# Gated delta rule and expert layer on eight cores: weight-side normalisation, earlier gate loads, and a new order of the end

## The edit

- Input: xs (twice-normalised input) is made by VectorE from the input with one scale `rboth`; ScalarE's eight copies go. TensorE turns xs first and xn later.
- Gates: the gate matrix is turned and copied before the last decay sums, stored at once, and its spread loads wait for the last `pairs` job. The first four products come ahead of the key columns on VectorE.
- Downs: 0 to 3 stand among the merges, 4 and 5 around the first solve, 6 to 12 in the loop, 13 to 17 behind it.
- Second norm: mean and gain are folded into W2 (`w2c`), bias into a row (`bias2`). TensorE turns the residual `x2` itself, multiplies it by `w2c` with tokens as rows, and VectorE applies scale and bias afterwards (`scale_and_bias`); gelu then gives rows that need no turning back.
- Order of the end: the last `move` stands ahead of the first output projection, `out_mean(3)` ahead of `out_turn(2)`.

```diff
 ROUTED = [n for n, (hf, m) in enumerate(STEPS) if m]
-PRODUCTS_AT = [[10], [11], [12], [13], [14], [15], [16], [17]]
-DOWNS_AT = [[0, 1], [2], [3], [4], [5], [6], [7], [8]]
+PRODUCTS_AT = [[10], [11], [12], [13], [14], [15, 16], [17], []]
+DOWNS_AT = [[6], [7], [8], [9], [10], [11], [12], []]
 GATES = BLKS - 1
...
         at_turned, ttb0, inv_turned, ttb = (sb(n, N) for n in ("at_turned", "ttb0", "inv_turned", "ttb"))
-        x2, h2, h2T, gelT = at_turned, ttb0, inv_turned, first[:, 0:N]
+        x2, pre, x2T, gel = at_turned, ttb0, inv_turned, ttb
         gdiag = sb("gdiag", N)
+        b2diag = bias2
         ogate = sb("ogate", 2 * N)
...
             sp.wait_ge(gate_stored, 16)
+            sp.wait_ge(*full_of("pairs", PARTS - 1))
             lines = gate_scr.rearrange("e t n -> (e t n)").rearrange("(e h k n) -> e h k n", e=2, h=2, k=2)
...
             for e in range(2):
-                sp.wait_ge(*copied("final", e))
+                sp.wait_ge(out_ready, e + 1)
                 sp.dma_start(out.rearrange("(s e p) d -> p s e d", e=2, p=P)[:, :, e, :],
...
             act.activation(rstd[:, :], lnw[:, :], ACT.Exp, scale=-0.5).then_inc(rstd_ready, 1)
-            for hf in range(2):
-                act.wait_ge(rstd_ready, 1)
-                for t in range(4 * hf, 4 * hf + 4):
-                    act.wait_ge(xn_ready, t + 1)
-                    ins = act.activation(tiles(xs)[:, t, :], tiles(xn[:, :])[:, t, :], ACT.Copy,
-                                         scale=rstd[:, TILES + t:TILES + t + 1])
-                ins.then_inc(xs_ready, 1)
             act.wait_ge(cst_loaded, 48)
...
             last_tap(2)
+            act.wait_ge(*full_of("gateT"))
+            act.activation(gateT[:, :], bank("gateT")[:, 0:P], ACT.Copy).then_inc(emptied("gateT"), 1)
             exp_of("fromst", fromst)
...
                 take_so(c)
+                if c == 3:
+                    take_yT(0)
                 if c + 2 < NC_SEQ:
...
             square_o(PARTS - 1)
-            take_yT(0)
-
-            def take_h2T(e):
-                act.wait_ge(*full_of("h2T", e))
-                act.activation(half(h2T[:, :], e), bank("h2T", e), ACT.Identity,
-                               scale=vecs[:, V_LN2G:V_LN2G + 1], bias=vecs[:, V_LN2B:V_LN2B + 1]) \
-                    .then_inc(emptied("h2T", e), 1)
-
-            def take_w2(e):
-                act.wait_ge(*full_of("w2", e))
-                act.activation(half(gelT, e), bank("w2", e), ACT.Gelu, bias=vecs[:, V_B2:V_B2 + 1]) \
-                    .then_inc(emptied("w2", e), 1)
-
-            take_h2T(0)
+
+            def take_x2T(e):
+                act.wait_ge(*full_of("x2T", e))
+                act.activation(half(x2T[:, :], e), bank("x2T", e), ACT.Copy).then_inc(emptied("x2T", e), 1)
+
+            def gelu2(e):
+                act.wait_ge(*copied("w2", e))
+                act.activation(half(gel[:, :], e), half(pre[:, :], e), ACT.Gelu).then_inc(gel_ready, 1)
+
+            take_x2T(0)
             take_yT(1)
-            take_w2(0)
-            take_h2T(1)
-            take_w2(1)
+            take_x2T(1)
+            gelu2(0)
+            gelu2(1)
...
             dve.wait_ge(rstd_ready, 1)
+            link(dve.tensor_tensor(rboth[:, :], rstd[:, 0:TILES], rstd[:, TILES:2 * TILES], ALU.mult))
+            for hf in range(2):
+                for t in range(4 * hf, 4 * hf + 4):
+                    ins = dve.tensor_scalar(tiles(xs)[:, t, :], tiles(xin[:, :])[:, t, :], mv3[:, t, 0:1],
+                                            rboth[:, t:t + 1], ALU.subtract, ALU.mult)
+                ins.then_inc(xs_ready, 1)
             for t in range(TILES):
...
             ins.then_inc(weights_scaled, 1)
+            dve.tensor_scalar(b2diag[:, :], ident, vecs[:, V_B2:V_B2 + 1], float(P), ALU.mult, ALU.mult)
+            dve.tensor_scalar(w2c[:, :], w2[:, :], vecs[:, V_LN2G:V_LN2G + 1], None, ALU.mult).then_inc(w2_scaled, 1)
             dve.wait_ge(exp_a_ready, 1)
...
+            for n in ROUTED[:4]:
+                product(n)
             f_col, e_col, end_col = (esums[:, k * NCH:(k + 1) * NCH] for k in range(3))
...
-            for n in ROUTED[:4]:
-                product(n)
             for q in range(PARTS):
...
             def add_ffn(hf):
+                if hf:
+                    dve.wait_ge(xres_ready, 2)
                 dve.wait_ge(*full_of("y", hf))
...
+            def take_weight_rows():
+
+                dve.wait_ge(w2_scaled, 1)
+                dve.wait_ge(*full_of("w2rows"))
+                dve.tensor_tensor(w2c[:, :], w2c[:, :], bank("w2rows")[:, 0:P], ALU.subtract)
+                dve.tensor_copy(bias2[:, :], bank("w2rows")[:, P:2 * P]).then_inc(emptied("w2rows"), 1)
+
...
+
+            def statistics(e):
+
...
-            def normalise2(e):
+            def scale_and_bias(e):
+
+                dve.wait_ge(*copied("w2rows"))
                 dve.wait_ge(rstd2_ready, e + 1)
-                m3 = t3(mv2[:, :], 2)
+                dve.wait_ge(*full_of("w2", e))
                 for n in range(4):
-                    ins = dve.tensor_scalar(tiles(h2[:, :])[:, 2 * n + e, :], tiles(x2[:, :])[:, 2 * n + e, :],
-                                            m3[:, 4 * e + n, 0:1], rstd2[:, 4 * e + n:4 * e + n + 1],
-                                            ALU.subtract, ALU.mult)
-                ins.then_inc(h2_ready, 1)
+                    to = slice((4 * e + n) * P, (4 * e + n + 1) * P)
+                    ins = dve.scalar_tensor_tensor(out=pre[:, to], in0=bank("w2", e)[:, n * P:(n + 1) * P],
+                                                   scalar=rstd2[:, 4 * e + n:4 * e + n + 1], in1=bias2[:, :],
+                                                   op0=ALU.mult, op1=ALU.add)
+                ins.then_inc(emptied("w2", e), 1)
             def sum_residuals(e):
-                for hf in range(2):
-                    dve.wait_ge(*copied("y", hf))
+                dve.wait_ge(*copied("y", 0))
                 xe = tiles(xin[:, :])[:, e::2, :]
...
             def output(e):
-                dve.wait_ge(xres_ready, e + 1)
-                dve.wait_ge(*full_of("final", e))
+                dve.wait_ge(*copied("y", 1))
+                dve.wait_ge(gel_ready, e + 1)
                 xe = tiles(xin[:, :])[:, e::2, :]
-                dve.tensor_tensor(xe, tiles(bank("final", e)), xe, ALU.add).then_inc(emptied("final", e), 1)
+                dve.tensor_tensor(xe, tiles(half(gel[:, :], e)), xe, ALU.add).then_inc(out_ready, 1)
...
             take_mq(0)
-            for c in range(NC_SEQ):
-                if c + 1 < NC_SEQ:
-                    take_mq(c + 1)
+            for c in range(NC_SEQ - 1):
+                take_mq(c + 1)
+                if c == 2:
+                    take_weight_rows()
+                if c == 6:
+                    out_mean(2)
                 for n in PRODUCTS_AT[c]:
                     product(n)
-                if c >= 2 and c % 2 == 0:
+                if c in (2, 4):
                     out_mean(c // 2 - 1)
-                if c >= 3 and c % 2:
+                if c in (3, 5):
                     out_turn((c - 3) // 2)
+            add_ffn(0)
+            residual(0)
             out_mean(3)
-            residual(0)
+            out_turn(2)
             out_turn(3)
-            normalise2(0)
-            add_ffn(0)
+            statistics(0)
+            sum_residuals(0)
             residual(1)
-            normalise2(1)
+            statistics(1)
+            scale_and_bias(0)
+            sum_residuals(1)
+            scale_and_bias(1)
             add_ffn(1)
-            sum_residuals(0)
-            sum_residuals(1)
             output(0)
...
             pe.wait_ge(cst_loaded, 48)
-            turn_input("xnT", xn[:, :], xn_ready, 4, 0)
             turn_input("xsT", xs, xs_ready, 1, 0)
             turn_input("xsT", xs, xs_ready, 1, 1)
-            turn_input("xnT", xn[:, :], xn_ready, 4, 1)
             rms(0)
             rms(1)
+            turn_input("xnT", xn[:, :], xn_ready, 4, 0)
             def norms(b2):
...
             project(0)
+            turn_input("xnT", xn[:, :], xn_ready, 4, 1)
             room("ab")
...
             project(3)
+            pe.wait_ge(gate_ready, 2)
+            room("gateT")
+            pe.transpose(bank("gateT")[:, 0:P], gfull, ident).then_inc(filled("gateT"), 1)
             sums_of("fromst", C_HEAD)
...
                 merge("mergeX", q, C, lambda k, s, c: at4[k, s, c, :], lambda k, s, c: tt4[k, s, c, HB:C])
+                if q % 2:
+                    down(q // 2)
             pe.wait_ge(inv_turned_ready, 1)
...
                       lambda k, s, c: mx_c[k, q, s, c % 2, :])
+                if q < 2:
+                    down(2 + q)
...
-            def turn_h2(e):
-                pe.wait_ge(h2_ready, e + 1)
-                turn(("h2T", e), [tiles(h2[:, :])[:, 2 * n + e, :] for n in range(4)])
+            def weight_rows():
+
```

(85 more changed lines are left out.)

## The computation

```python
xn = layernorm(x)                                    # no gain or bias
# attention branch
h  = rmsnorm(layernorm(xn) * ln1_g + ln1_b, rms_in_w)
q, k, v = conv_silu(h @ Wq), conv_silu(h @ Wk), conv_silu(h @ Wv)   # 4 taps; q, k then l2-normed
g, beta = -exp(A_log) * softplus(h @ Wa + dt_bias), sigmoid(h @ Wb)
# per step t and head: S *= exp(g); d = (v - k.S) * beta; S += k (x) d; o = q.S
o  = rmsnorm(o, o_norm_w) * silu(h @ Wg)
x1 = xn + o @ Wo
attn = gelu((layernorm(x1) * ln2_g + ln2_b) @ W2 + b2) + x1
# expert branch: 2 shared and 16 routed experts of width 64, top 4 by softmax
ffn = sum_shared(gelu(xn @ up) @ down) + sum_routed(gate * (gelu(xn @ up)) @ down)
out = x + attn + ffn
```

## Baseline

| what | value |
|---|---|
| time, median of 3 runs | 146.59 us (145.55 to 213.89) |
| the profiled execution: its own time | 145.3 us |
| the profiled execution: span of the slowest core | 143.5 us |
| spans of the eight cores | 141.7 to 143.5 us |
| busy: PE, DVE, ACT, POOL | 110.7, 97.8, 71.1, 11.8 us |
| chain that ended last, by engine | PE 51%, DVE 15%, ACT 14%, issue 9%, POOL 4%, DMA 3% |
| mean granted TensorE clock of the slowest core | 0.911 |

### One profiled run, no edit

One profiled execution on the slowest core, in us unless ns is written; L12 is line 12 of the kernel. 1 busy time (PEld: TensorE's weight loads), 2 busy tenths in 40 slices (PEclk: granted clock), 3 DMA queues, 4 the chain that ended last, 5 costly groups with the idle time before them and its releaser, 6 DMA issues.

```text
span 143.5 us, 4652 instructions; the slowest of 8 cores (141.7 to 143.5 us)
## 1 busy us (share of the span) xinstructions
PE 110.7 (77%) x2023; PEld 68.6 (48%) x2052; DVE 97.8 (68%) x277; ACT 71.1 (50%) x128; POOL 11.8 (8%) x18
## 2 busy tenths in 40 slices
PE   0029699677798999999036477999999999999650
PEld 0027267223367333345036466857777777437410
DVE  0672269975969999999999381303359594998551
ACT  3069765999767666679800012022544563402340
POOL 3000000000000000000000000000050406170300
PEclk9999999999999999999755555589999999999997
DMA  3995000000000049999800000000000000000013
GB/s 103 192 291 181 0 2 0 0 7 0 0 0 5 23 112 217 226 215 224 183 5 5 5 5 0 5 0 5 5 5 5 5 5 0 5 0 0 0 42 104
DMA packets 4211, 7.82 MB, mean 55 GB/s; under 512 B 736, under 2 KB 3168, under 8 KB 3680
## 3 DMA queue, kind: packets, MB, share of 16 engines
q1 hardware_dynamic: 4192, 7.54, 21.9%
HBM read 6.94 MB, written 0.59 MB: 53 GB/s over the span
## 4 chain that ended last, share of the span: by engine, by line
PE 51%; DVE 15%; ACT 14%; issue 9%; POOL 4%; DMA 3%; POOLq 1%; SPq 0%; DVEq 0%; ACTq 0%
PE ps L904 20%; PE ps L1071 6%; PE ps L1041 5%; PE ps L1098 5%; PE ps L944 4%; PE ps L1086 3%; PE ps L909 3%; POOL orr L325 3%; PE ps L1019 3%; DMA xin<-in_x_dram 3%; DVE region_conv L605 2%; DVE region_conv L818 2%; ACT region_norm L380 2%; ACT region_conv L369 2%; DVE region_conv L813 1%
## 5 line engine op out<-in xcount | busy, mean ns | idle before, releaser
L944 PE MATMUL ps<-hid,wdown 128*128 128x512 f32 x36 | 18.5, 632 | 0.0
L605 DVE SCALAR_TENSOR_TENSOR region_conv<-ps,vecs,region_conv 128x506 f32<-128x506 f32 (+2 forms) x24 | 17.0, 737 | 1.2 <-ACT region_conv L363 1.2
L904 PE MATMUL ps<-xnT,wup 128*128 128x512 f32 x36 | 16.6, 614 | 0.0
L480 ACT ACTIVATE region_wu<-ps 128x384 f32<-128x384 f32 x8 | 3.9, 491 | 23.0 <-PE ps L1071 23.0
L395 ACT ACTIVATE hid<-ps 128x512 f32<-128x512 f32 x18 | 10.7, 597 | 5.2 <-PE ps L904 5.1
L904 PE MATMUL ps<-hn,wproj 128*128 128x512 f32 x24 | 11.6, 606 | 1.3 <-DVE hn L591 1.3
L323 POOL TENSOR_TENSOR omr<-oms,small 128x8 f32<-128x8 f32 x4 | 1.2, 295 | 116.7 <-DVE oms L804 116.7
L904 PEld LDWEIGHTS ps<-xnT,wup 128*128 128x128 f32 x36 | 5.5, 189 | 10.4 <-ACT hid L395 9.7
L794 DVE TENSOR_TENSOR inv_turned<-gdiag,ps 128x128 f32<-128x128 f32 x8 | 2.3, 283 | 11.9 <-PE ps L1086 11.9
L909 PE MATMUL ps<-cst,xn 128*128 128x128 f32 x8 | 2.1, 424 | 9.8 <-DVE xn L572 9.8
L1071 PE MATMUL ps<-region_norm,ttb 32*32 32x96 f32 x256 | 8.8, 288 | 0.3
(11 more groups left out here) (143 smaller groups left out, 219.4 us busy)
## 6 DMA issues: line engine op xcount, KB each, us to landing
gates<-scratch_gate_dram SPq DMA_DIRECT2D x4, 512.0 KB, 9.1
region_first<-scratch_gate_dram SPq DMA_DIRECT2D x4, 512.0 KB, 15.5
wup<-in_wup_dram SPq DMA_DIRECT2D x1, 576.0 KB, 7.5
wdown<-in_wdown_dram SPq DMA_DIRECT2D x1, 576.0 KB, 9.0
xin<-in_x_dram SPq DMA_DIRECT2D x2, 256.0 KB, 4.1
out_dram<-xin SPq DMA_DIRECT2D x2, 256.0 KB, 2.4
cst<-in_consts_dram SPq DMA_DIRECT2D x1, 416.0 KB, 5.4
hid<-in_wproj_dram SPq DMA_DIRECT2D x1, 388.0 KB, 5.6
```

The lines of the kernel that those rows point to most:

```text
L605: ins = dve.scalar_tensor_tensor(out=to, in0=src, scalar=w, in1=to, op0=ALU.mult, op1=ALU.add)
L904: pe.matmul(bank(*job), lhs, rhs, start=True, stop=True).then_inc(filled(*job), 1)
L944: ins = pe.matmul(bank("yT", hf), wdown[:, m * P:(m + 1) * P], hid[:, n * HALF:(n + 1) * HALF], start=(m == 0), stop=(m == BLKS - 1))
```

## Expected

TensorE was taken to bound the middle and one dependent chain the end. Start 1, middle 3, clock 1, loop 1 and end 2 sum to 8 us, from 146.6 to 138.6 us, range 134.5 to 143.0.

## Timing with the edit

The edit saved 1.5% of the run time.

| | before | changed |
|---|---|---|
| time, median | 146.07 us (4 runs, 145.0 to 213.89) | 143.69 us (4 runs, 143.55 to 143.91) |
| ratio changed / before, without the run of 213.89 us | | 0.9854, 95% interval 0.9804 to 0.9903 |
| profiled execution: its time, span of the slowest core | 145.3 us, 143.5 us | 143.66 us, 141.9 us |
| the comparison made again, on chip 5 | 146.12 us (7 runs) | 142.23 us (4 runs), ratio 0.9765 (0.9698 to 0.9832) |

The kernel got faster by 1.5%, and by 2.3% when the comparison was made again, where 5.5% (8 of 146.6 us) had been forecast.

A forecast was written before the change was run, and what follows sets the result against it.

The forecast's parts named there:

- Middle, "3 us less": Up to solve(0): gate loads issued about 3 us earlier end before the merges, removing the 5.47 us gap; 3 us less.
- 1 us for the clock: Middle: downs in the merges fill TensorE's gaps; only part of the low clock goes, 1 us (all: 4 us or more).
- That the gate loads are what made the gap: Ahead of the merges that resumed at 73.86 us: the 5.47 us without work was taken to be the gate loads' work.
- The products ahead of the key columns, netting nothing: Middle: four products (2.49 us) move ahead of the key columns, netting nothing on VectorE; solve(0) waits for VectorE at about 79.4.
- Start, "about 1 us": Start: VectorE makes xs from the input itself, so ScalarE's eight copies leave the path; about 1 us less.
- Loop, "1 us less": Loop: the first output projection leaves it and two small pieces enter; 1 us less.
- End, "2 us less": End: second normalisation (1.11 us) and last transposes (0.66 us) go, statistics run alongside, queued VectorE operations give some back; 2 us less.
- The way to the other side: Gap stays, products delay solve(0) (+2.5 us), clock falls for longer (+2 us), start and end give only 3.5 us: 147.6 us.

## Afterwards

### Why the prediction was half right

Forecast: 146.6 to 138.6 us, 8 us less, with a range from 134.5 to 143.0. Measured: 143.69 us, against 146.07. The direction was right, the gain was under a third of the forecast, and the time lies 0.7 us outside the range. **The main cause: on the slowest of the eight cores TensorE's granted clock is at 0.50 (1.2 GHz) for 20.5 us, from 72 us on. There each of the downs that were moved ahead of the first solve takes 2.0 us instead of 1.05. In the same execution, a core of the same die without that stretch ended at 136.0 us, the slowest at 141.9 us; 5.9 us is more than the 5.1 us that the measured time lies above the forecast.** That it is the clock and not the work: two more products of 1.0 us each, put where TensorE had waited, cut the stretch from 13.7 to 20.5 us down to at most 3.4 us on all eight cores, and the median core's span from 139.8 to 136.5 us. In two of five executions they also took the time from 142.2 to 139.5 us; in the other three some cores ran at a mean clock of 0.84 to 0.93, of which more below, and the median time of the five (142.94 us) is no gain.

- *Middle, "3 us less", and 1 us for the clock.* This step (the gate loads end ahead of the merges, the moved downs fill TensorE's gaps, the first solve comes 3 us sooner and the low clock costs less) failed: from the first merge to the first solve, 15.84 us became 17.07 us on the slowest cores. The waits did go that the profile puts down to "issue" (it shows nothing that was waited for): 8.44 us of them before, 0.79 us after. In their place came five downs of 1.27 + 4 x 2.0 = 9.3 us. At a clock of 1.00 five downs are 5.3 us, and on the core without 0.50 the whole took 12.74 us: 3.1 us less, as forecast. The prediction saw the clock of 0.60 in its own rows and priced it as a term to be won (1 us), and not as what the moved work would be paid in. It also reasoned on one core, where the time is the largest of eight.
- *That the gate loads are what made the gap.* Somewhat more than half right. With the gate loads moved alone in the kernel before, TensorE's gap ahead of the third mergeX job went from 4.96 to 1.98 us and the first solve came 2.8 us sooner (medians of cores 4 to 7).
- *The products ahead of the key columns, netting nothing.* On the core without 0.50 the first solve came at 80.93 us, which the prediction had at 79.4 us of the old time less 1 us for the start. VectorE had the first block for it at 79.09 us on that core, near the forecast; TensorE was the last to be ready, with its fifth down until 80.9 us, which the sum had not placed.
- *Start, "about 1 us".* It gave 0.3 us on the slowest cores (41.29 to 41.01 us at the first pair product), and on the median of the eight cores the first pair product came 0.45 us later (40.63 to 41.08 us). ScalarE's copies did leave the path: VectorE had xs at 10.66 us and the first normalised half 0.86 us sooner (15.89 against 16.75 us). But the two mean products of the first norm took 3.78 us instead of 3.08, and the second half came only 0.39 us sooner. These products took 2.45 to 3.08 us on the eight cores before and 3.43 to 3.78 us after. On the six cores where they took 3.78 us the records of the granted clock begin only behind them, at 17.3 to 18.6 us; before, the first record, at 1.00, began at 11.7 to 15.5 us. Ahead of the products TensorE had transposes for 4.06 us before and for 2.05 us now. So the start most likely paid in clock as well; what was granted ahead of the first record is not shown.
- *The ups.* Not in the sum at all: 25.27 us became 27.10 us. On both of the cores compared in the changed kernel the clock was at 0.81 for 15.2 us there. Before the change cores 0 to 3 had that (27.3 to 27.9 us) and cores 4 to 7 not (25.3 to 25.6 us); in the repetition on chip 5 no core of the changed kernel had it in the profiled execution. It isn't the change's doing as far as this shows, and its 1.8 us are about as large as the difference between 143.69 and 142.23 us.
- *Loop, "1 us less".* 2.3 us less on the slowest cores (37.36 to 35.09), 4.0 us less on the core without 0.50. Part of this is the clock's: the loop ran at 0.50 for 11.6 us before, for 7.3 and 0 us on these two cores. What the first output projection was worth was not measured apart. This and the end are what the measured gain consists of.
- *End, "2 us less".* 2.1 us (23.70 to 21.60 us). The 1.11 us of normalising and the 0.66 us of turning back are gone; applying scale and bias stands in their place. For the first half it began at 133.27 us, behind the statistics, and held up the second half's W2 product: both halves use one PSUM bank, so this product, whose input was copied at 133.38 us, began at 134.51 us, when the bank had been emptied at 134.36 us. The same 1.1 us stand between copy and product on all eight cores; a second bank was not tried.
- *The way to the other side* (the gap stays, the clock falls for longer, 147.6 us) did not come, but its second condition is near to what happened: the clock stayed low for 20.5 us on the slowest core.

The sum on the slowest cores (start, ups, merges, loop, end): -0.28 + 1.83 + 1.23 - 2.27 - 2.10 = -1.6 us, which is 143.5 to 141.9 us.

The Trainium skill's page "TensorE: Matmul & The Clock Gate", Part 1, says that the array's clock is halved unless activity releases it. The trace agrees: 2.08 us for a down at 0.50, 1.13 us at 1.00, and added work took the stretch away or left 3.4 us of it.

### What to carry to other kernels

Work moved into the gaps of an engine whose clock is granted by its activity costs what it costs at the clock of that stretch: read the granted clock beside the gap, and price the moved work at it. A little more work in the waits, even products that nobody reads, can lift the low clock (two of them brought the median core from 139.8 to 136.5 us), but the time followed in two of five executions only. With many cores, forecast the slowest: look at the spread of clocks and spans before summing on one core. Here three of eight cores ended near 136 us, and the time was that of the one at 141.9 us.

### What the runs showed of the hardware

- *A third clock.* Besides 1.00 and 0.50 the records show 0.81, from about 55 us on in the ups. It held for 6.2 and 15.2 us on the two dies of the changed kernel, for some 17 us on cores 0 to 3 before, and from 55.6 to 138.2 us on cores 0 and 1 with four added products, where cores 2 and 3 of that die never had it. There cores 0 and 1 ended about 10 us behind core 2 (144.5 against 133.8 us). The Trainium skill's page "TensorE: Matmul & The Clock Gate", Part 1, tells of a peak-current limiter that takes a whole die to 13/16 once three of its cores run dense products, and holds it while the load lasts. The level agrees (0.81). The extent agrees for the stretches of 6 to 17 us, which all four cores of a die had, and does not for the long ones, which took cores 0 and 1 here and left cores 2 and 3 of the same die alone; and on the die with 6.2 us it ended at 62 to 63 us, while the ups went on to 67 us and later.
- *Open.* Which kernels are held at 0.81 to the end was not settled. Judged by mean clocks under 0.88, the changed kernel was so in none of 8 executions, with two added products in 2 of 5, with four in all 6, with eight in 4 of 6, with the six downs put back into the loop in all 5, and the kernel before with early gate loads in all 6, while the kernel before had none in the 7 beside it on that chip. More TensorE work alone doesn't explain the last two.
- *Small products seem to outrun their instructions.* In the kernel before, core 5, the records of the instruction queue show no packet between 46.8 and 71.2 us; then one of 16 KB, which took 1.36 us; the gate loads' last packet began at 71.6 us, and TensorE resumed at 73.86. With the early loads (core 4): packet 68.5, last gate load 68.8, TensorE 71.08. In the changed kernel (core 4): 69.5, 68.2 and 71.98. The records don't say which engine a packet is for, and no run changed the packets; by these times a burst of 32x16 products runs dry and goes on about 2.5 us after a packet (2.5 to 2.7 us in the three), even with the loads gone, and the packet comes later when they are in the way. The downs between the merges cover most of that. The Trainium skill's page "Runtime: NRT & Kernel Launch", section "Instruction fetch mechanics", gives blocks of 16 KiB for 256 instructions and calls their cost mostly hidden. The size of the packets agrees. If the waits of 5.47, 1.16 and 1.81 us before are of this kind, as their times suggest, the cost was not hidden with products this small.
